# Pairwise tower of embeddings: a first chunk in three segments of 128, 128 and 256 samples, with larger groups of gathers

**Profiler page.** One profiled execution on the slowest core, in us unless ns is written; L12 is line 12 of the kernel. 1 busy time (PEld: TensorE's weight loads), 2 busy tenths in 40 slices (PEclk: granted clock), 3 DMA queues, 4 the chain that ended last, 5 costly groups with the idle time before them and its releaser, 6 DMA issues.

```text
span 816.2 us, 16514 instructions
## 1 busy us (share of the span) xinstructions
PE 760.2 (93%) x4672; PEld 300.2 (37%) x4672; DVE 649.9 (80%) x610; ACT 643.9 (79%) x5196; POOL 484.2 (59%) x518
## 2 busy tenths in 40 slices
PE   0379997999999999999999999999999999999998
PEld 0145544455533333333333333333333333333333
DVE  0189879789955989999988788898999897889950
ACT  0099639799928999897678967996998999599952
POOL 6777666767766777777777776766676667000000
PEclk9999999999999999999999999999999999999999
DMA  9711111111121112112121211112121112001000
GB/s 334 217 40 39 26 37 35 40 38 39 25 53 26 51 26 53 26 25 52 28 52 25 52 26 50 26 25 49 26 53 30 46 25 53 1 2 27 2 1 0
DMA packets 34644, 36.40 MB, mean 45 GB/s; under 512 B 18676, under 2 KB 20980, under 8 KB 34424
## 3 DMA queue, kind: packets, MB, share of 16 engines
q0 software_dynamic: 16384, 16.81, 9.1%
q1 hardware_dynamic: 18168, 18.53, 7.8%
HBM read 26.91 MB, written 0.01 MB: 33 GB/s over the span
## 4 chain that ended last, share of the span: by engine, by line
PE 77%; ACT 9%; DVE 5%; issue 4%; POOL 4%; DMA 1%; DVEq 0%
PE y_ps L504 24%; PE y_ps L526 18%; PE sum_ps L540 15%; ACT batch_products L666 9%; PE layer_ps L556 5%; PE y_ps L519 4%; PE layer_ps L559 3%; DVE products L741 2%; PE y_ps L462 2%; POOL kept_rows L404 2%; POOL rows L404 2%; DVE batch_products L760 2%; PE y_ps L507 1%; PE y_ps L573 1%; DVE products L749 1%
## 5 line engine op out<-in xcount | busy, mean ns | idle before, releaser
L666 ACT ACTIVATE batch_products<-batch_products 128x64 f32<-128x64 f32 x2576 | 615.4, 243 | 71.6 <-DVE batch_products L760 71.5
L666 ACT ACTIVATION_READ_ACCUMULATOR batch_products<-batch_products 128x1 f32 x2576 | 487.6, 189 | 0.0
L404 POOL DMA_INDIRECT rows<-tbl_dram,idx x384 | 362.6, 944 | 157.4 <-issue 106.1
L749 DVE TENSOR_TENSOR products<-y_ps,xt 128x1024 f32<-128x1024 f32 (+1 forms) x224 | 255.2, 1196 | 34.7 <-PE y_ps L505 33.9
L760 DVE TENSOR_TENSOR batch_products<-y_ps,kept_rows 128x1024 f32<-128x1024 f32 x192 | 224.7, 1215 | 31.6 <-PE y_ps L528 27.0
L504 PE MATMUL y_ps<-xt,kernel_sb 64*128 64x512 f32 (+1 forms) x448 | 216.4, 606 | 1.7 <-DVE xt L772 0.9
L505 PE MATMUL y_ps<-xt,kernel_sb 64*128 64x512 f32 (+1 forms) x448 | 216.5, 607 | 0.0
L526 PE MATMUL y_ps<-kernel_sb,xt 64*128 64x512 f32 x384 | 199.5, 628 | 3.5 <-DVE xt L772 1.7
L528 PE MATMUL y_ps<-kernel_sb,xt 64*128 64x512 f32 x384 | 199.5, 629 | 0.0
L540 PE MATMUL sum_ps<-products,selector 128*32 128x512 f32 (+1 forms) x1520 | 148.1, 514 | 8.4 <-DVE products L741 3.3
L404 POOL DMA_INDIRECT kept_rows<-tbl_dram,idx x128 | 121.0, 945 | 50.3 <-issue 36.6
(11 more groups left out here) (54 smaller groups left out, 381.7 us busy)
## 6 DMA issues: line engine op xcount, KB each, us to landing
kernel_sb<-pair_kernel_dram SPq DMA_DIRECT2D x15, 512.0 KB, 11.2
rows<-tbl_dram,idx POOLq DMA_INDIRECT x384, 2.4
special<-xt SPq DMA_DIRECT2D x48, 128.0 KB
kept_rows<-tbl_dram,idx POOLq DMA_INDIRECT x128, 2.4
special<-xt SPq DMA_DIRECT2D x32, 64.0 KB
w_sb<-w_dram SPq DMA_DIRECT2D x1, 1024.0 KB
w_sb<-w_dram SPq DMA_DIRECT2D x1, 512.0 KB
kernel_sb<-pair_kernel_dram SPq DMA_DIRECT2D x1, 256.0 KB, 2.7
```

Of the source, the lines that this page charges most:

```text
L404: pool.indirect_dma_start(rows_of(g, q, t)[:, h, :], None, tables[j], bass.IndirectOffsetOnAxis(ap=idx[:, n, j:j + 1], axis=0)).then_inc(l ...
L666: last = nc.scalar.activation(product, product, ACT.Copy, accum_out=batch_sums(unit)[:, column:column + 1])
L749: nc.vector.tensor_tensor(into[:, :, 0:size], y[:, :, 0:size], by, ALU.mult).then_inc(unit_done, 1)
```

**Timings so far.**

| quantity | value |
|---|---|
| time, median of 3 | 817.91 us (817.77 to 818.90) |
| profiled execution | 818.0 us, span 816.2 us |
| TensorE matmul busy | 760.2 us, 93% |
| VectorE busy | 649.9 us, 80% |
| ScalarE busy | 643.9 us, 79% |
| GpSimd busy | 484.2 us, 59% |
| granted TensorE clock | 0.998 |

**Task.**

```python
e = jnp.stack([tbl_0[ids[:, 0]], ..., tbl_31[ids[:, 31]]], axis=1)      # 2048 x 32 x 64
row_idx, col_idx = np.triu_indices(32, k=1)                            # 496 pairs
p, q = e[:, row_idx, :], e[:, col_idx, :]
z = jnp.einsum('bpe,fpe,bpf->bp', p, kernel, q)
h = jnp.concatenate([z, dense_ctx], axis=1)
h = jnp.maximum(h @ W_top1 + b_top1, 0.0)                              # 512 -> 512
h = jnp.maximum(h @ W_top2 + b_top2, 0.0)                              # 512 -> 256
y = h @ W_top3                                                         # 256 -> 1
```

**Patch.** The first chunk is cut into three segments of one, one and two tiles. `lane`, the set of semaphores of a segment, counts segments within a chunk. Gathers are issued in groups of 8 pairs of tables for one and two tiles, and of 4 pairs for four tiles; before, they were 4 and 2. The first 32 gathers wait for no earlier group. In a one-tile segment `quad` computes 128 columns for each duo. VectorE sums every eighth batch in the second segment too, and `BURSTS` is another list.

```diff
--- before.py
+++ after.py
@@ -15,10 +15,12 @@
 N = 512
 TILES = N // P
 CHUNKS = B // N
-SEGMENTS = ((0, 0, 2), (0, 2, 4), (1, 0, 4), (2, 0, 4), (3, 0, 4))
+SEGMENTS = ((0, 0, 1), (0, 1, 2), (0, 2, 4), (1, 0, 4), (2, 0, 4), (3, 0, 4))
 PAIRS = F // 2
 
 KEPT = 4
+UNPACED = 32
+PAIRS_IN_FLIGHT = {1: 8, 2: 8, 3: 4, 4: 4}
 ROW_RING = 4
 XT_RING = 22
 Y_RING = 3
@@ -30,15 +32,15 @@
 MIXED = 4
 SPECIAL_BEHIND = {5: 0, 8: 1, 12: 2}
 GRAIN = 4
-DVE_SHARE = (8, 6, 6, 6, 6)
+DVE_SHARE = (8, 8, 6, 6, 6, 6)
 BURSTS = (
-    "000006 000402 400301 200000 000101 400301 200001 000200 000001 700100 000001 600301 900000 100002 210601",
-    "400000 000003 400403 700502 100101 700200 200102 000202 400500 500200 600302 800001 101000T 002000 003001",
-    "001001 000300 400121 003351 400521 200200 001101 504301 600401 300301 600201 400400 400101 300400 500200",
-    "600101 000001 400302 700000 000100 100200 600202 402001 000300 100100 002101T 400120 300001 100100 000221",
-    "402511 003000 500301 401000 000001 713400 300100 200201 400200 200301 002021 400300 701200 503501 512201",
-    "400200 000001 200201 400400 000001 500301 703502T 501401 100100 500001 100500 104101 714500 614301 700000",
-    "010200 404500 101010 500300 000001 602600 600100 000100 200200 600120 600000T",
+    "000006 500001 000303 710101 600100 200303 210201 610202 000003 710200 720102 500000 300001 400101 510000",
+    "710602 600002 400000 610101 200202 700503 600000 000300 100102 400100 600203 600402 500201 200400 600100",
+    "000001 000001 003100T 301301 003411 514400 401201 400301 501301 401401 300100 400001 501400 601402 501201",
+    "501401 300200 300101 501100 000001 602502 512300 502401 010000 602401T 401301 200200 501401 514400 000001",
+    "502300 502300 000001 200101 600000 514400 000001 512300 412401 602401 612400 502401 402201 300100 300102",
+    "000000T 300100 402300 501500 000001 520000 503500 000001 504300 000100 200100 514400 504000 200200 502400",
+    "000001 200200 300100 300200 302400 600000 302000T",
 )
 
 
@@ -49,6 +51,10 @@
 def tiles(g):
 
     return range(SEGMENTS[g][1], SEGMENTS[g][2])
+
+
+def lane(g):
+    return g - first_of(chunk(g))
 
 
 def half(g):
@@ -105,16 +111,17 @@
 LAYERS = ([(1, n, kb) for n in range(4) for kb in range(4)] + [(2, n, kb) for n in range(2) for kb in range(4)]
           + [(3, 0, kb) for kb in range(2)])
 GROUPS = 7
+LANES = 1 + max(lane(g) for g in range(len(SEGMENTS)))
 FIELDS = [(g, q, h) for g in range(len(SEGMENTS)) for q in range(PAIRS) for h in range(2)]
 
 
 def opens_flight(field):
     g, q, h = field
-    return h == 0 and q % (4 if half(g) else 2) == 0
+    return h == 0 and q % PAIRS_IN_FLIGHT[len(tiles(g))] == 0
 
 
 FLIGHT = [n for n, field in enumerate(FIELDS) if opens_flight(field)]
-LANDED_FIRST = {FIELDS[n]: FIELDS[n - 1] for n in FLIGHT if FIELDS[n] > (0, KEPT + 1, 1)}
+LANDED_FIRST = {FIELDS[n]: FIELDS[n - 1] for n in FLIGHT if n >= UNPACED}
 BANK_ENDS = [min(QUADS, Z_QUADS * (kb + 1)) - 1 for kb in range(Z_BANKS)]
 
 
@@ -270,8 +277,8 @@
         layer_ps = psum("layer_ps", [P, N])
 
         ids_landed = [sem(f"ids_landed{i}") for i in range(2)]
-        kept_landed = [[sem(f"kept_landed{lane}_{q}") for q in range(KEPT)] for lane in range(2)]
-        rows_landed = [[sem(f"rows_landed{lane}_{i}") for i in range(ROW_RING)] for lane in range(2)]
+        kept_landed = [[sem(f"kept_landed{i}_{q}") for q in range(KEPT)] for i in range(LANES)]
+        rows_landed = [[sem(f"rows_landed{i}_{n}") for n in range(ROW_RING)] for i in range(LANES)]
         identity_cleared = sem("identity_cleared")
         identity_made = sem("identity_made")
         selector_cleared = sem("selector_cleared")
@@ -301,10 +308,6 @@
             if q < KEPT:
                 return kept_rows[:, chunk(g) % 2, t, 2 * q:2 * q + 2]
             return rows[:, (q - KEPT) % ROW_RING, t]
-
-        def lane(g):
-
-            return int(SEGMENTS[g][1] > 0)
 
         def landed(g, q):
             return kept_landed[lane(g)][q] if q < KEPT else rows_landed[lane(g)][(q - KEPT) % ROW_RING]
@@ -515,7 +518,7 @@
             def quad(y, g, number):
 
                 for a in (2 * number, 2 * number + 1):
-                    d, q, place = PLACE[DUO[a]], DUO[a][2], slice(half_place(a) * (N // 2), half_place(a) * (N // 2) + N // 2)
+                    d, q, place = PLACE[DUO[a]], DUO[a][2], slice(half_place(a) * (N // 2), half_place(a) * (N // 2) + len(tiles(g)) * P)
                     nc.tensor.matmul(y[:, 0, place], kernel_sb[low, d, :], x_of(g, q)[low, :], start=True, stop=True)
                     last = nc.tensor.matmul(y[:, 1, place], kernel_sb[high, d, :], x_of(g, q)[high, :], start=True, stop=True)
                 last.then_inc(unit_ready, 1)
@@ -738,8 +741,9 @@
                     if kind == "quad":
                         lower, upper = sorted(slot_of(step[1], DUO[a][1]) for a in duos)
                         by = xt[:, lower:upper + 1:upper - lower, cols].unsqueeze(1).to_broadcast([P, 2, 2, size])
-                        nc.vector.tensor_tensor(into.rearrange("p b (d n) -> p b d n", d=2),
-                                                y[:].rearrange("p b (d n) -> p b d n", d=2), by, ALU.mult).then_inc(unit_done, 1)
+                        nc.vector.tensor_tensor(into.rearrange("p b (d n) -> p b d n", d=2)[:, :, :, 0:size],
+                                                y[:].rearrange("p b (d n) -> p b d n", d=2)[:, :, :, 0:size], by,
+                                                ALU.mult).then_inc(unit_done, 1)
                     else:
                         if of == "block":
                             by = x_of(step[1], s).unsqueeze(1).to_broadcast([P, 2, size])
```

**Outcome.** The kernel now needs 1.3% less time.

The changed kernel takes 808.29 us (median of 6 runs, 807.12 to 809.56), the kernel before beside it 818.84 us (817.77 to 820.41). The ratio is 0.9872, with a 95% interval of 0.9859 to 0.9886: some 10 us faster, at the lower edge of the forecast range and more than three times the forecast gain.

A forecast was written before the change was run, and what follows sets the result against it. The prediction took TensorE as the limit, busy 760 of 816 us, with most idle time at the front. Its terms, -10 - 4 + 11 = -3 us, gave 815.0 us, range 808.0 to 824.0 us.

The forecast's parts named there:

- an earlier first product: Kernel start: six pairs need 12 gathers, not 24; products start some 13 us earlier, less 3 us of waits: 10 us off.
- the larger groups and the new order: Behind the start: bigger gather groups and the changed work list may take some 4 us from waits there.
- finer work on TensorE: Two small segments: 128-column records cost over half of 256-column ones, adding 6 us in products and 5 us in sums.
- small waits: Waits behind the kernel's start, from which bigger gather groups and the changed work list may take some 4 us.
- new waits: Kernel start: one tile's work arrives thinly, a pair every 2.3 us; 3 us allowed before TensorE has a backlog.
- The other side: Weight loads bound 128-column records on TensorE: 25 us of added work, not 11, so 829 us; slower by over 0.2%: 0.30.

**Why the prediction was wrong.**

The direction was right, the size was not: 815.0 us was forecast and 808.29 us measured, and two of the three terms that made the sum failed. The prediction took 10 us off for an earlier first product and 4 us for the larger groups and the new order, and added 11 us for finer work on TensorE.

**Main cause.** The kernel became faster because of the new order of the work behind the first chunk, which lets TensorE wait less for VectorE, together with the larger groups of gathers, which bring the rows that this order asks for earlier. With these two alone, and the first chunk left in two pieces, the kernel took 800.1 us, ratio 0.9797 to the kernel before. The new order alone gave 810.4 us and waited 10.7 us for rows; the groups alone gave 819.2 us, nothing. That the gain is time waited for VectorE was shown by halving VectorE's multiplications behind the first chunk: the stretch behind it fell from 592.7 to 561.6 us with the old order, but only from 575.3 to 570.5 us with the new one.

**The 4 us for the larger groups and the new order.** This is the term that failed most: the runs show 17 us. The prediction spoke of small waits and gave no sum for them, and the idle time shown for TensorE in that stretch is indeed small: 4.8 us from 200 to 400 us and 0.6 us from 400 to 600 us, in the kernel before. The loss was inside the busy time. A unit of work (one `duo` or one batch) takes 0.86 us on TensorE without a stall and 1.22 us on VectorE, so in a run of units without other work TensorE falls back to VectorE's pace, and only the sums and the layers, which VectorE has no part in, let it catch up. Counted in the two lists behind the first chunk, with a turn as half a unit: the old one has 74 such runs, of up to 10.5 units, 11 of them of 8 units or more; the new one has 90, the longest 7.5 units. The traces bear this out. With the old order TensorE's records follow each other at full pace, 0.43 us or close to it, up to the fourth unit of a run, and some 0.55 us apart behind the middle of the fifth. With VectorE's work halved they stay at full pace to the end of the runs. What the distances have over 0.43 us, from 225 to 760 us, adds up to 31 us with the old order and 14 us with the new one, both with the larger groups: about the 17 us. No list with other lengths was run.

**The 10 us from an earlier first product.** The prediction took 13 us of earlier start and allowed 3 us for new waits. The first product started at 22.39 us, where 22 had been forecast, but partly by luck. The 37 instructions that it counted as gathers hold 6 that only fill constants and the identity, and gathers start 1.25 us apart and not 1.1, so 12 fewer of them are 15 us. Against that, the rows of the last one were turned 5.5 us after its start and not 2.6, at a time when the DMA engines were full (share 1.03 from 20 to 25 us, 0.77 from 30 to 35 us in the kernel before). That the other transfers made the landing longer was not tested. Nothing of the 10 us was left at the end of the first chunk. The operand called `special`, put together from turned rows by four copies, came late: its copies stood behind four small loads on SyncE's queue, TensorE waited 7.8 us for it, and the first batch started at 36.26 us, where it had been 35.74. The first chunk ended 11.0 us later than before, at 232.3 for 221.3 us. With those copies issued from ScalarE's queue it ended at 224.4 us, and the kernel took 800.6 us instead of 808.3. The prediction looked at what starts first, and not at the inputs of the units that stand behind it in the order. The hold was there to be read: in the kernel before, the same copies were issued only at 31.56 us.

**The 11 us for finer work.** This held as a cost in busy time. A record of a product of 128 columns cost 40.1 us / 272 = 0.147 us where about 0.144 had been taken, and one of a sum 23.3 / 608 = 0.038 us for 0.040. Against half of a 256-column record, 288 records of products cost 288 x (0.147 - 0.124) = 6.6 us more, and the sums 23.3 - 304 x 0.064 = 3.8 us more: 10.4 us for 11. Small records are not slow as such, though: within a run they start 0.11 us apart, half of the 0.22 us of 256 columns. What they have over half lies at the starts of the runs and in the first twelve, from 22.4 to 25 us, which were 0.21 us apart. The other side, weight loads that would make a record of 128 columns cost as much as one of 256, did not come: these had cost 0.25 and 0.064 us. The 25 us that the prediction named for that case were also too low for its own condition: 304 more sums at 0.064 us and 144 more products at up to 0.25 us would be up to 55 us.

**What the three pieces are worth.** In this change they cost about 6 us (ratios 0.9872 and 0.9797), so the measured gain is that of the order and the groups, less that. Without the stall the kernel with three pieces (800.6 us) and the one with two (800.1 us) are equal within the noise. The end of the first chunk, 224.4 us with three pieces and 219.9 us with two, does not decide it either: with two pieces it lay anywhere from 219.9 to 223.8 us, the latter at a granted clock of 0.96 from 80 to 160 us, the former at 1.00, and the trace with 224.4 us has 0.94 there.

**What stays open.** Behind the first chunk in three pieces the old order took 599.0 us, and 592.7 us behind the one in two: 6 us, of which one wait of 4.0 us for ScalarE is seen, at a clock that was lower too (0.98 for 1.00 from 220 to 400 us). Whether the three pieces without the stall, with an order made for them, could beat the two was not tried.

**What to carry to other kernels.**

Where one engine is at 93% to 100% "busy", compare the distance between the starts of its like records with the shortest distance in the trace: here a batch took 1.13 us for 0.86 us, the difference was a quarter of its time, and none of it stood as idle time. Where some of an engine's work must keep pace with a slower engine and some is its own, spread the latter among the former, and look whether the inputs then still come in time: here the larger groups of gathers gave nothing alone, and some 9 us with the new order. Before counting on an earlier start, follow each input of the first units to its queue, with what that queue still has to issue.

**What the runs showed of the hardware.**

Four loads of 8 KB, issued behind the 16 pieces of the kernel weights and the network's weights on SyncE's queue, held the issuing engine for 12.89 us, and everything it had to issue with them. In the kernel before it was 13.13 us. The same engine took 8.25 us for twelve issues of 512 KB pieces. Why the small loads take so long to issue was not tested.

The distance between like records also showed the clock. From 37 to 40 us the changed kernel's batch records start 0.85 us apart; the granted clock of the window from 20 to 40 us is 0.77, and of its two levels (1.2 and 2.4 GHz) the distance is that of the lower. TensorE had stood still for 7.8 us ahead of it. With the stall removed the records at 28 us were 0.43 us apart, the higher level. In the kernel before, the batch records from 36.7 to 41 us were 0.85 us apart too, with a granted clock of 1.00 in the row of the window from 20 to 40 us, after a start in which TensorE was almost idle. The first twelve 128-column records of the changed kernel, from 22.4 us on, were 0.21 us apart where later ones were 0.11 us apart, also with 1.00 in the row of 20 to 25 us. So there the row of the clock did not show the lower level, and the distances did. The Trainium skill, Perfetto Trace Analysis, section "Tensor Engine Instruction (MATMUL, LD_WEIGHTS)", says that the end of a TensorE record is estimated and not observed; the trace agrees, with records of 0.59 us that start 0.43 us apart.
